# A fused transformer block: the prologue's loads, statistics, V jobs and weight remainders in another order, and three q-k buffers

## What was changed

- Loads: batches 0 to 2 are loaded in the prologue, between the weights; batches 3 to 7 in slots 0 to 4 of the first batch.
- Statistics: 12 row tiles (batches 0 to 2) in the prologue; the other 20 are spread over 14 slots of the first two batches, with their square root and inverses in the third.
- V jobs 2 and 3 move to slots 0 and 1 of the first batch, the remainders of the network's and the output's weights to slots 0, 3 and 4. The remainders of the q, k and v weights are made by halves.
- The approximate scores of the first three pairs are mixed by chunks with the jobs, and the first two chunks of exact scores stand ahead of V jobs 0 and 1.
- GpSimd fills the stacks after two weight remainders are there; the constant row is a part of the mask that is copied, and its own fill of the stacks is gone.
- `qk` has three buffers instead of two.

```diff
+        if first and (slot, place) in ((0, 3), (1, 1)):
+            found.append(("V", 2 + slot))
...
-                ("V", 0), ("V", 1), ("V", 2), ("V", 3), ("Q", 4)]
-
-    APPROX_READ = [("K", 1), ("K", 2), ("V", 1)]
-    APPROX_MADE = [("K", 2), ("K", 3), ("V", 1)]
+                ("V", 0), ("V", 1), ("Q", 4)]
+    APPROX_PRO = {("Q", 2): (0, 0, 2), ("K", 2): (0, 2, CH), ("Q", 3): (1, 0, 2), ("K", 3): (1, 2, CH),
+                  ("V", 0): (2, 0, 2), ("V", 1): (2, 2, CH)}
+    FIRST_STATS, NEXT_STATS = (TT, 3 * TT), (3 * TT, NB * TT)
+    STAT_SLOTS = [(n, slot) for n in range(2) for slot in range(PAIRS)][1:-1]
+    STAT_TWICE = NB * TT - 3 * TT - len(STAT_SLOTS)
+    def stats_at(n, slot):
+        if (n, slot) not in STAT_SLOTS:
+            return None
+        k = STAT_SLOTS.index((n, slot))
+        t = 3 * TT + k + min(k, STAT_TWICE)
+        return t, t + 1 + (k < STAT_TWICE)
...
-        qk = sb("qk", [P, 2, 4, T], f16)
+        QB = 3
+        qk = sb("qk", [P, QB, 4, T], f16)
...
 # SyncE
+            load_x(1)
             sp.dma_start(w_raw[:, 2, :], wvT).then_inc(w_in_vo, 16)
+            load_x(2)
...
-            for n in range(1, NB):
-                load_x(n)
...
+                        if first and c == 1 and slot + 3 < NB:
+                            load_x(slot + 3)
...
 # GpSimd
+            pool.memset(mask_k[D:D + 1, :], MSC).then_inc(consts, 1)
+            pool.wait_ge(consts, 13)
+            pool.wait_ge(w_lo_done, 2)
+            pool.memset(wout[:, :, :], 0.0).then_inc(consts, 1)
+            pool.memset(mx[:, :, 2 * TT:P], 0.0).then_inc(consts, 1)
+            pool.memset(v_hi[:, :, :, :, D:VW], 1.0).then_inc(consts, 1)
+            pool.wait_ge(consts, 16)
             for s in range(SB):
                 for part, m in ((K_MX, mask_k), (Q_MX, mask_q)):
                     pool.tensor_copy(...)
-            pool.wait_ge(consts, 15 + 2 * SB)
-            pool.memset(stack[D:D + 1, :, K_MX, :, :], MSC).then_inc(consts, 1)
...
 # ScalarE
-                    if positive(g - 1):
+                    if positive(g - QB + 1):
...
+                    if job[:2] == ("V", 0):
+                        for c in range(2):
+                            exp(0, 0, c)
+                        p_high(0, 0, 0)
...
-                        root(TT, NB * TT, stat_steps(TT))
...
+                    if job[:2] == ("Q", 2):
+                        root(*FIRST_STATS, stat_steps(TT))
...
+                    if (n, slot) == (2, 0):
+                        root(*NEXT_STATS, stat_steps(TT) + stat_steps(2 * TT))
...
 # VectorE
-            def weights_low(which):
-                for w in which:
-                    dve.wait_ge(w_hi_done, w + 1)
-                    V.scalar_tensor_tensor(w_lo[:, w, :], w_raw[:, w, :], WS, w_hi[:, w, :], ALU.mult, ALU.subtract).then_inc(w_lo_done, 1)
+            def weights_low(w, half):
+                s = slice(half * (HD // 2), (half + 1) * (HD // 2))
+                dve.wait_ge(w_hi_done, w + 1)
+                V.scalar_tensor_tensor(w_lo[:, w, s], w_raw[:, w, s], WS, w_hi[:, w, s], ALU.mult, ALU.subtract).then_inc(w_lo_done, 1)
+            def win_low():
+                dve.wait_ge(w_hi_done, 5)
+                V.scalar_tensor_tensor(win_lo[:, :], win_raw[:, :], WS, win_hi[:, :], ALU.mult, ALU.subtract).then_inc(w_lo_done, 1)
...
-                weights_low((0, 1))
+                weights_low(0, 0)
+                weights_low(1, 0)
                 for job in numbered_prologue():
                     read(0, *job)
+                    if job[:2] == ("X", 0):
+                        weights_low(0, 1)
+                        weights_low(1, 1)
+                        statistics(TT, 2 * TT)
+                    if job[:2] == ("Q", 0):
+                        weights_low(2, 0)
+                    if job[:2] == ("K", 0):
+                        weights_low(2, 1)
+                    if job[:2] == ("Q", 1):
+                        statistics(2 * TT, 3 * TT)
                     if job[:2] == ("K", 1):
-                        statistics(*rest)
+                        variances(*FIRST_STATS, done)
+                    if job[:2] in APPROX_PRO:
+                        p, c0, c1 = APPROX_PRO[job[:2]]
+                        for c in range(c0, c1):
+                            maxes(p, p, c)
+                        if c1 == CH and p < 2:
+                            max_rows(0, p)
                     if job[:2] == ("K", 2):
-                        weights_low((2, 3))
...
+                        inverses(*FIRST_STATS, done, 2)
...
+                    if slot == 1 and n == 2:
+                        inverses(*NEXT_STATS, stat_steps(TT) + stat_steps(2 * TT), 3)
...
+                        if c == 2 and stats_at(n, slot):
+                            statistics(*stats_at(n, slot))
+                        if c == 2 and (n, slot) == (1, PAIRS - 1):
+                            variances(*NEXT_STATS, stat_steps(TT) + stat_steps(2 * TT))
+                        if first and (slot, c) == (0, 4):
+                            win_low()
+                        if first and slot in (3, 4) and c == 0:
+                            weights_low(3, slot - 3)
...
 # TensorE
+                low_parts = {("Q", 0): 1, ("K", 0): 2, ("V", 0): 6}
+                pe.wait_ge(consts, IDENTITY)
+                for j in numbered_prologue():
+                    if j[:2] in low_parts:
+                        pe.wait_ge(w_lo_done, low_parts[j[:2]])
                     if j[:2] == ("V", 0):
-                        pe.wait_ge(w_lo_done, 5)
+                        pe.wait_ge(consts, ALL_CONSTS)
+                        scores(0, 0, 0)
+                    if j[:2] == ("V", 1):
+                        scores(0, 0, 1)
                     job(0, True, *j, x_read=1 if j[:2] == ("Q", 0) else None)
...
```

More of the change, by code:

```diff
@@ L265, in transformer_block @@
         relu_done = sem("relu_done")
+        IDENTITY, WOUT_CLEAR, ALL_CONSTS = 12, 14, 16 + 2 * SB
         block = ctx.enter_context(nc.Block())
@@ L315, in stack_up @@
             def stack_up(g, p, high, done):
-                b, s = p % 2, p % SB
+                b, s = g % QB, p % SB
                 sp.wait_ge(hi_done, high)
@@ L347, in prologue @@
                         if which == 2:
-                            sp.wait_ge(consts, 16 + 2 * SB)
+                            sp.wait_ge(consts, ALL_CONSTS)
                             sp.sem_inc(sp_on, 1)
@@ L391, in _ @@
                                pattern=[[1, P]], channel_multiplier=-1).then_inc(consts, 1)
-            pool.memset(v_hi[:, :, :, :, D:VW], 1.0).then_inc(consts, 1)
-            pool.memset(wout[:, :, :], 0.0).then_inc(consts, 1)
-            pool.memset(mx[:, :, 2 * TT:P], 0.0).then_inc(consts, 1)
             pool.affine_select(out=mask_q[:, :], in_=mask_q[:, :], compare_op=ALU.not_equal, fill=MOST16, base=D + 1,
@@ L401, in _ @@
                                pattern=[[-1, P]], channel_multiplier=1).then_inc(consts, 1)
-            pool.wait_ge(consts, 15)
+            pool.wait_ge(consts, 12)
+            pool.memset(mask_k[D:D + 1, :], MSC).then_inc(consts, 1)
[5 more added lines that the diff above has]
+            pool.wait_ge(consts, 16)
             for s in range(SB):
@@ L481, in high @@
                 else:
-                    if positive(g - 1):
+                    if positive(g - QB + 1):
                         for h in range(2):
-                            act.wait_ge(st_in[(which - 2) % SB][h], 32 * uses(n, which - 2))
-                        act.wait_ge(mx_in[(which - 2) % SB], 32 * uses(n, which - 2))
-                    nc.scalar.activation(qk[:, which % 2, QH if kind == "Q" else KH, :], src[:, :], ACT.Copy,
+                            act.wait_ge(st_in[(which - QB) % SB][h], 32 * uses(n, which - QB))
+                        act.wait_ge(mx_in[(which - QB) % SB], 32 * uses(n, which - QB))
+                    nc.scalar.activation(qk[:, g % QB, QH if kind == "Q" else KH, :], src[:, :], ACT.Copy,
                                          scale=1 / WS).then_inc(hi_done, 1)
@@ L515, in prologue @@
                 for job in numbered_prologue():
+                    if job[:2] == ("V", 0):
+                        for c in range(2):
+                            exp(0, 0, c)
+                        p_high(0, 0, 0)
                     high(0, *job)
+                    if job[:2] == ("X", 0):
+                        weights_high((2,), w_in_vo, 32)
+                    if job[:2] == ("K", 0):
+                        weights_high((3,), w_in_vo, 32)
                     if job[:2] == ("K", 1):
-                        weights_high((2, 3), w_in_vo, 32)
                         act.wait_ge(w_in_ffn, 16 * 14)
                         nc.scalar.activation(win_hi[:, :], win_raw[:, :], ACT.Copy, scale=WS).then_inc(w_hi_done, 1)
-                        act.wait_ge(consts, 13)
+                        act.wait_ge(consts, WOUT_CLEAR)
```

(45 more changed lines are left out.)

## What the kernel has to compute

```python
xn = _layernorm(x)                                  # x: 8 x 512 x 128, f32
q = einsum('ntc,hdc->nhtd', xn, w_q); k = ...; v = ...
a = softmax(where(causal, -inf, einsum('nhtd,nhsd->nhts', q, k) * scale))
att = einsum('nhts,nhsd->nthd', a, v).reshape(n, t, -1) @ w_o
s = einsum('btd,dm->btm', xn, Win) + bin_
h = relu(s[..., None] * W1 + b1)                    # 64 units x 16
ffn = (einsum('btmh,mh->btm', h, W2) + b2) @ Wout + bout
out = x + att + ffn
```

## The kernel as it stood

| | |
|---|---|
| Time, median of 3 (lowest to highest) | 640.36 us (639.57 to 641.77) |
| The profiled execution: time, span | 640.24 us, 638.5 us |
| TensorE busy, mean granted clock | 585.7 us (92%), 0.98 |
| VectorE busy | 570.7 us (89%) |
| ScalarE busy | 538.3 us (84%) |
| GpSimd busy | 462.4 us (72%) |
| Chain that ended last | PE 56%, POOL 17%, issue 12%, ACT 7%, DVE 6% |

### One profiled run, no edit

The page is one execution under the profiler, slowest core; times in us unless marked ns, Lnnn a source line. Parts: engine busy times, 40 slices in busy tenths (PEclk is TensorE's granted clock), DMA queues, the critical chain, the costliest instruction groups (busy, mean ns, idle before and its releaser), DMA issues.

```text
span 638.5 us, 22051 instructions
## 1 busy us (share of the span) xinstructions
PE 585.7 (92%) x7696; PEld 430.0 (67%) x7696; DVE 570.7 (89%) x1821; ACT 538.3 (84%) x1043; POOL 462.4 (72%) x532
## 2 busy tenths in 40 slices
PE   0568999999999999999999999999999999999674
PEld 0125777777777777777777777777777777777452
DVE  7787999899999999899999999899999999999632
ACT  2328899889999899889999899889999899889861
POOL 9004698768977598768877598758877598758881
PEclk9869999999999999999999999999999999999997
DMA  9432333434344343444344343434334343444000
GB/s 267 103 91 55 85 83 91 100 89 98 85 100 102 76 102 93 101 94 103 76 99 101 85 101 85 101 91 101 85 94 102 75 115 81 102 101 101 20 1 17
DMA packets 67598, 58.32 MB, mean 91 GB/s; under 512 B 8608, under 2 KB 67104, under 8 KB 67488
## 3 DMA queue, kind: packets, MB, share of 16 engines
q1 hardware_dynamic: 67488, 56.91, 37.3%
HBM read 4.32 MB, written 2.10 MB: 10 GB/s over the span
## 4 chain that ended last, share of the span: by engine, by line
PE 56%; POOL 17%; issue 12%; ACT 7%; DVE 6%; POOLq 0%; DMA 0%; ACTq 0%; DVEq 0%
PE job L738 20%; PE score L738 15%; PE y L738 12%; POOL p_lo L415 7%; PE approx L738 6%; POOL fg L430 6%; POOL ft L427 4%; PE job L773 3%; ACT fr L509 2%; ACT p L493 2%; ACT p_hi L500 2%; DVE approx L645 1%; DVE stats L570 1%; DVE xn L598 1%; PE approx L813 1%
## 5 line engine op out<-in xcount | busy, mean ns | idle before, releaser
L415 POOL TENSOR_TENSOR p_lo<-p,p_hi 128x512 f16<-128x512 f32 x256 | 304.3, 1194 | 111.7 <-ACT p_hi L500 111.1
L645 DVE CUSTOM_DVE_ANT_0 approx<-approx,maskb 128x512 f32<-128x512 f32 (+3 forms) x512 | 241.6, 506 | 18.0 <-PE approx L738 17.7
L493 ACT ACTIVATE p<-score 128x512 f32<-128x512 f32 x320 | 197.7, 618 | 44.0 <-PE score L738 43.8
L500 ACT ACTIVATE p_hi<-p 128x512 f16<-128x512 f32 x320 | 209.1, 654 | 1.7
L738 PE MATMUL score<-stack 128*128 128x128 f16 (+6 forms) x1408 | 209.3, 264 | 0.6 <-ACT p L493 0.6
L738 PE MATMUL y<-v_hi,p_hi 128*128 128x65 f16 x1280 | 149.3, 194 | 12.2 <-POOL p_lo L415 9.4
L738 PE MATMUL y<-v_lo,p_hi 128*128 128x64 f16 x1280 | 149.6, 193 | 0.0
L738 PE MATMUL y<-v_hi,p_lo 128*128 128x65 f16 x1280 | 149.5, 193 | 0.0
L738 PEld LDWEIGHTS y<-v_hi,p_hi 128*128 128x128 f16 x1280 | 120.4, 97 | 33.4 <-POOL p_lo L415 16.1
L738 PE MATMUL approx<-stack 128*128 128x512 f16 (+3 forms) x512 | 122.9, 302 | 7.8 <-DVE mx L645 3.7
L738 PEld LDWEIGHTS y<-v_lo,p_hi 128*128 128x128 f16 x1280 | 118.5, 98 | 8.4
(11 more groups left out here) (84 smaller groups left out, 959.6 us busy)
## 6 DMA issues: line engine op xcount, KB each, us to landing
stack<-qk SPq DMA_DIRECT2D x384, 128.0 KB, 2.4
xs<-x_dram SPq DMA_DIRECT2D x8, 256.0 KB, 5.7
out_dram<-res SPq DMA_DIRECT2D x8, 256.0 KB, 2.6
stack<-mrow SPq DMA_DIRECT2D x64, 2.0 KB
w_raw<-wqT_dram SPq DMA_DIRECT2D x1, 512.0 KB, 3.9
w_raw<-wkT_dram SPq DMA_DIRECT2D x1, 512.0 KB, 5.7
w_raw<-wvT_dram SPq DMA_DIRECT2D x1, 512.0 KB, 6.6
w_raw<-wo_dram SPq DMA_DIRECT2D x1, 512.0 KB, 7.9
```

Source lines behind the costliest of these rows:

```text
L415: pool.tensor_tensor(p_lo[:, p % 2, s], p32[:, p % 2, s], p_hi[:, p % 2, s], ALU.subtract).then_inc(p_lo_pool, 1)
L493: nc.scalar.activation(p32[:, p % 2, c * 512:(c + 1) * 512], score_bank[(CH * p + c) % 2][:, :], ACT.Exp, scale=SCALE).then_inc(exp_done, 1)
L500: nc.scalar.activation(p_hi[:, p % 2, c * 512:(c + 1) * 512], p32[:, p % 2, c * 512:(c + 1) * 512], ACT.Copy).then_inc(p_hi_done, 1)
L645: last = V.tensor_tensor_reduce(src[:, at:at + w], src[:, at:at + w], maskb[:, T - w:T], 1.0, LOWEST, ALU.add, ALU.max, mx[:, b, h * TT + ...
```

## Timing with the edit

The kernel needs nearly the same time, 0.26% less.

| | before | after |
|---|---|---|
| Time, median of 20 (lowest to highest) | 640.66 us (638.1 to 642.39) | 638.86 us (635.88 to 640.54) |
| Ratio to before | | 0.9974, 95% interval 0.9962 to 0.9986 |
| The profiled execution: time, span | 640.24 us, 638.5 us | 638.20 us, 636.4 us |
| TensorE, VectorE, ScalarE busy | 585.7, 570.7, 538.3 us | 590.0, 564.8, 541.5 us |

What follows compares the result with a forecast made beforehand. Before the first batch a chain mostly through VectorE bounds the kernel; afterwards TensorE and VectorE are nearly always busy. Savings of 10.9 us plus 2 us, 13 in all, less 5 us charged, gain 8 us: 632.5 us, range 626.5 to 637.5 us.

Steps and rivals of the forecast that it cites:

- freeing the normalising instructions of GpSimd: Prologue: with GpSimd held back, four instructions that took 3.96 us should take about 0.34 us each, saving 2.6 us.
- making only half of a weight remainder: Prologue: the first job needs only half of each q and k weight remainder, saving 1.6 us of 3.12 us.
- The moved statistics: Prologue: 20 of the 28 statistics leave VectorE's chain, saving 3.9 us of 5.41 us.
- two V jobs: Prologue: two V jobs leave the chain, each taking 0.69 us of VectorE with it, 1.4 us saved.
- the output weights' remainder: Prologue: this remainder leaves VectorE's chain, saving another 1.4 us if it costs what an earlier one did.
- closed waits: Prologue: the third buffer and finer mix of approximate scores and jobs should close some waits, estimated at 2 us.
- 6.7 us of VectorE's work against 5.6 us of idle time: First two batches: moved work lands where VectorE's idle time is not always where wanted; 2.5 us charged.
- Their matmuls: First batch: matmuls of the moved V jobs, included without a separate figure in the 5 us charged.
- The table swap: Third batch: ScalarE swaps its table for the square root and back, 2 x 1.28 us, most of it exposed.
- The strongest case for a slower kernel: Crowded first slots give back all the prologue's gain as VectorE and ScalarE delay scores: about 643 us, slower 0.06.

## Afterwards

### Why the prediction was right on the direction and wrong on the size

**Main cause.** The new prologue started the first product with V 8.58 us earlier (57.33 to 48.75 us). Of this lead, by which the changed kernel is ahead of the kernel before at the same place, 6.4 us were given back later: 1.3 us in slots 0 to 2 of the first batch, 2.0 us in its slots 3 and 4, 0.3 us in the rest of the first two batches, 2.8 us at the turn from the second batch to the third. For 4.1 us of them the moved work is shown to be the cause: 1.8 us were gone with the remainder of the output weights taken out of slots 3 and 4, 2.3 us with the table loads and the aggregates taken out of the turn. 2.2 us were left in the profiled execution, 1.8 us in the medians (640.66 to 638.86 us). The forecast was 632.5 us, as 13 us gained less 5 us given back; the range ended at 637.5 us. Of the 5.8 us that are missing, 4.4 us lie in the prologue and 1.4 us in what was given back.

**Up to the first Q job: the sum near, its terms not.** 2.6 us were forecast from freeing the normalising instructions of GpSimd and 1.6 us from making only half of a weight remainder; the first Q job came 4.9 us earlier (15.45 to 10.53 us). Normalising gave 2.85 us (3.96 to 1.11 us). The halves gave only 0.4 us, as VectorE then waited 1.07 and 0.26 us for the high halves from ScalarE. The other 1.67 us were not in the forecast: small instructions of the first statistics had been held up too (one took 0.76 us, another 0.96 us, now 0.17 us each), so normalising starts earlier. That the sum came so near is partly luck. That GpSimd held up the normalising instructions is shown: with its wait taken away again the four took 3.96 us and the kernel 639.99 us (ratio to before 0.9999, interval 0.9984 to 1.0014). Each of them then takes about as long as one of GpSimd's copies, 1.05 us. The Trainium skill, "SBUF — State Buffer", section "SBUF: two separate sides", calls the port pair that VectorE and GpSimd share an exclusive lock: an instruction of VectorE in a two-port mode, or with two inputs in SBUF while GpSimd reads SBUF, and one of GpSimd block each other for a whole instruction. The trace agrees, with 0.99 us for each of four against 0.335 us (median) elsewhere. But GpSimd's wait was worth less at the end than at the start: 4.3 us at the first Q job, 1.3 us at the first product with V.

**The moved statistics: their own saving is not shown.** 3.9 us were forecast for 20 of 28 statistics. With the terms before, 8.1 us should have been won at the first maximum of approximate scores; it came 7.53 us earlier (27.24 to 19.71 us). But the stretch from the first Q job to there gave only 2.6 us (11.79 to 9.18 us): 28 statistics in 5.50 us became 8 in 1.72 us, and 3.9 us of weight remainders (2.13, 0.83 and 0.92 us) moved into it.

**Behind it: the step that failed most.** Another 4.8 us were forecast between the first maximum and the first product with V: two V jobs (1.4 us), the output weights' remainder (1.4 us) and 2 us of closed waits. Measured: 1.05 us (8.58 less 7.53). The forecast took this stretch for a chain of VectorE's work, from which work can be taken at its duration. But VectorE's busy time in it fell by 6.7 us (23.53 of 30.09 us to 16.82 of 29.04 us), and 5.7 us of that turned into waiting. The output weights' remainder filled time in which VectorE waits: put back into the prologue of the changed kernel it left the first product with V at 49.2 us, within the scatter of traces without it (48.6 to 49.3 us). And the change did not only close waits, it opened one: the order put the eviction of V job 0, which makes its high half, on ScalarE behind an exponential whose scores TensorE makes after that job, and VectorE stood idle for 5.38 us. With the eviction moved ahead of that exponential the first product with V started at 46.3 us and the kernel took 635.77 us (ratio to before 0.9927, interval 0.99 to 0.9954).

**Given back in the first batch: named, but in the wrong places.** 2.5 us were charged for 6.7 us of VectorE's work against 5.6 us of idle time over two batches. Where statistics alone were added that was enough: over the 10 slots from slot 5 of the first batch to slot 6 of the second, with 12 of the 20, the lead fell by only 0.3 us. The largest loss sat in slots 3 and 4, where VectorE is busy 19.86 us of 20 and where the remainder of the output weights (2 x 0.68 us) was put: 2.0 us. With the remainder in the prologue these slots lost 0.2 us and the kernel took 635.53 us (ratio to before 0.9916, interval 0.9888 to 0.9944). An average of 5.6 us idle said nothing about these two slots. The 1.3 us in slots 0 to 2, where the two V jobs went, were not tested. Their matmuls, six in 0.66 us of TensorE for each job, stand in the forecast at next to nothing, as 2.5 us and 2 x 1.28 us already make up its 5 us; that they are the cause is not shown.

**The table swap: right in mechanism, about right in size.** 2 x 1.28 us on ScalarE, mostly exposed, were forecast; 2.8 us were lost there. The first load starts at 194.57 us and the next exponential at 197.40 us, 2.83 us later, and with the tables in place the loss was 2.8 us whether the aggregates of the statistics stood in one piece or not. The Trainium skill, "ScalarE: Activation LUTs", section "What ACT_TABLE_LOAD costs", gives 1283 ns for a load, as here, and 2.66 us with a drain for each switch; an estimate from that for the two switches here is 5.3 us, and the trace shows 2.83 us with the root between them. What the forecast missed is that the 20 aggregates in one piece hold VectorE at the same place: with a copy in place of the square root, so no table load, 1.4 us were still lost; with the aggregates spread as well, 0.5 us, at 636.31 us (ratio to before 0.9908, interval 0.9883 to 0.9933). The two overlap, so taking one out alone shows too little or nothing.

**The sum.** Prologue 13 us forecast, 8.6 us measured; given back 5 us forecast, 6.4 us measured. Both missed to the same side. With the copy, the early remainder and the earlier eviction together the kernel took 632.63 us (ratio to before 0.9888, interval 0.986 to 0.9915), and its trace led by 8.1 us. That is the size that was forecast, but by another sum: the forecast had charged for the tables, and the copy does without them, which leaves batches 3 to 7 wrongly scaled. The strongest case for a slower kernel was that the crowded first slots give all of the gain back (643 us). Slots 0 to 4 of the first batch gave back 3.3 us of 8.6 us, all places together three quarters.

### What to carry to other kernels

Price moved work by the slot that it leaves and the slot that it enters, not by its duration: 1.3 us of VectorE cost nothing that can be seen in a prologue that waits and 1.8 us in two slots where VectorE was 99% busy. When an order is changed, follow each in-order queue and look for an instruction that stands behind one whose input is made later; here one such place cost 2.5 us. Where two engines are held up over the same slots, it can be that only the longer hold-up counts, as here (2.8 us with table loads on ScalarE, with or without the aggregates on VectorE; 1.4 us with the aggregates alone), so an experiment that takes away one of them needs its partner.

### What the runs showed of the hardware that was not expected

The small instructions of the first statistics (a 128x4 `tensor_scalar`) also took 0.76 and 0.96 us beside GpSimd's copies, and 0.17 us each without them. With 4 columns they were held up about as long as the normalising instructions with 128 (0.99 us each), near the 1.05 us of one copy.

TensorE's granted clock falls to its lower level (1.2 of 2.4 GHz) for a few us late in some executions and not in others. In the last batch of the run with a copy for the square root and the aggregates spread, the windows show (us; busy PE, PEld, DVE, ACT, POOL; granted clock, DMA share, GB/s)

```profile
590.00:594.00 4.00, 1.79 (x27) 1.03 (x25) 3.00 (x10) 2.69 (x5) 3.82 (x5) 0.99 0.01 3
594.00:598.00 4.00, 4.00 (x49) 3.51 (x48) 0.87 (x5) 1.89 (x4) 2.05 (x2) 0.58 0.00 0
```

and in the changed kernel

```profile
590.00:594.00 4.00, 2.74 (x37) 1.63 (x36) 3.50 (x13) 3.37 (x8) 3.63 (x6) 1.00 0.02 6
594.00:598.00 4.00, 2.36 (x47) 2.12 (x46) 1.33 (x5) 2.23 (x5) 3.88 (x4) 1.00 0.00 0
```

In the first of these runs TensorE was busy 1.79 us of 4 before its clock fell. That alone does not decide it: in the kernel before it was busy 1.79 us of 4 as well, from 594 to 598 us, and the clock stayed at 1.00 behind it. The cause stays open. In the run in which the clock fell the lead fell by 1.4 us there, from 4.07 to 2.65 us. A gain of a few us is therefore read before the last batch, or from medians of many executions.
